# Adaptive-layer-norm block: score maxima over two PSUM banks, and projections that share the ring of the transposed scores

## What was changed

The plain scores get two pairs of neighbouring banks in place of three single banks. The matmuls of both heads for the same half of the keys fill one pair, and one reduce of VectorE over 128x2x512 takes both maxima; a pair is written again when the reduce of two pairs earlier is done. The `aux` bank is gone. A filled-in projection takes the next place in the ring of the three transposed-score banks, behind the four matmuls of its step, and the order of use is worked out for a phase (`turn_of_banks`). It waits until the exponential of the user three places back is done; the third transposed-score matmul of the next step waits until the projection is read. The last fills of the last phase, where no maxima run any more, go round the four single banks of the two pairs, and the lead-in and the tail go round seven banks as before, in another order.

```diff
@@ Phase
-        late = [(name, k) for i, name, k in self.plan if i is not None and not maxima_run(self, i)]
-        self.beside = late[1::2]
-        self.late = late
+        self.late = [(name, k) for i, name, k in self.plan if i is not None and not maxima_run(self, i)]
+        self.ring = self.turn_of_banks()
...
+    def turn_of_banks(self):
+
+        if self.by_turns:
+            return []
+        at = {i: (name, k) for i, name, k in self.plan}
+        ring = []
+        for i in range(STEPS):
+            ring += [4 * i + n for n in range(4)]
+            if i in at and at[i] not in self.late:
+                ring.append(at[i])
+        assert all(isinstance(user, int) for user in ring[-BANKS:])
+        return ring
+
+    def turn(self, user):
+
+        n = self.ring.index(user)
+        return (n - len(self.ring)) % BANKS, self.ring[n - BANKS] if n >= BANKS else None
...
-        scores = [pb(f"scores{i}", [P, HALF]) for i in range(BANKS)]
+        scores = [pb(f"scores{i}", [P, 2, HALF]) for i in range(PAIRS)]
         acc = pb("acc", [P, HALF])
-        aux = pb("aux", [P, HALF])
-
-        turns = [aux] + scores + scoresT
+
+        single = [scores[n // 2][:, n % 2, :] for n in range(2 * PAIRS)]
+        turns = scoresT + single
...
@@ bank
-            if (name, k) in ph.beside:
-                return scores[0]
-            n = sum(ph.order[name, k])
-            return turns[n % len(turns)] if ph.by_turns and name != "maxT" else aux
+            if (name, k) in ph.late:
+                return single[ph.late.index((name, k)) % len(single)]
+            if ph.by_turns:
+                return turns[sum(ph.order[name, k]) % len(turns)]
+            return scoresT[ph.turn((name, k))[0]]
...
@@ TensorE
-            def max_scores(ph, i, n):
+            def max_scores(ph, i, kh):
 
                 hp, kt = divmod(i, KT)
                 slot = (hp + 2) % RING
-                m = 4 * i + n
-                h, kh = S_ORDER[n]
-                count = 4 * KT * (GROUPS * ph.b + 2) + m
-                if (kt, n) == (0, 0):
+                pair = 2 * KT * (GROUPS * ph.b + 2) + 2 * i + kh
+                if (kt, kh) == (0, 0):
 
                     pe.wait_ge(stack_in[slot], 16 * len(BLOCKS) * (2 * ph.b + (hp + 2) // RING + 1))
 
-                wait_past(pe, scores_used, freed(m, count))
-                mm(scores[m % BANKS][:, :], q_of(slot, h)[0:STACK, kt * P:(kt + 1) * P],
-                   k_of(slot, h)[0:STACK, kh * HALF:(kh + 1) * HALF], start=True, stop=True).then_inc(scores_full, 1)
+                wait_past(pe, scores_used, pair - PAIRS + 1)
+                for h in range(2):
+                    mm(scores[kh][:, h, :], q_of(slot, h)[0:STACK, kt * P:(kt + 1) * P],
+                       k_of(slot, h)[0:STACK, kh * HALF:(kh + 1) * HALF], start=True, stop=True).then_inc(scores_full, 1)
+
+            def take_turn(ph, user):
+
+                place, prior = ph.turn(user)
+                if prior is None:
+                    wait_past(pe, exp_done, 4 * STEPS * ph.b - BANKS + place + 1)
+                elif isinstance(prior, int):
+                    wait_past(pe, exp_done, 4 * STEPS * ph.b + prior + 1)
+                else:
+                    wait_read(ph, *prior)
+                return scoresT[place]
 
             def exponents(ph, i, n):
 
                 hp, kt = divmod(i, KT)
                 slot = hp % RING
-                m = 4 * i + n
                 h, qh = T_ORDER[n]
                 if (kt, n) == (0, 0):
 
                     pe.wait_ge(max_loaded, 32 * (GROUPS * ph.b + hp + 1))
 
-                wait_past(pe, exp_done, freed(m, 4 * STEPS * ph.b + m))
-                mm(scoresT[m % BANKS][:, :], k_of(slot, h)[0:ROWS, kt * P:(kt + 1) * P],
+                mm(take_turn(ph, 4 * i + n)[:, :], k_of(slot, h)[0:ROWS, kt * P:(kt + 1) * P],
...
                 n = [(a, c) for _, a, c in ph.plan].index((name, k))
-                by_turns = ph.by_turns
-                back = len(turns) if by_turns and name != "maxT" else 1
-                if (name, k) in ph.late[1:]:
-                    back = 2
-                if (name, k) in ph.beside[:1]:
-                    pe.wait_ge(scores_used, 4 * STEPS * BATCH)
-                elif n >= back:
-
-                    wait_read(ph, *ph.plan[n - back][1:])
+                if (name, k) in ph.late:
+                    turn = ph.late.index((name, k))
+                    if turn < len(single):
+
+                        pe.wait_ge(scores_used, 2 * STEPS * BATCH)
+                    else:
+                        wait_read(ph, *ph.late[turn - len(single)])
+                elif not ph.by_turns:
+                    take_turn(ph, (name, k))
+                elif n >= len(turns):
+                    wait_read(ph, *ph.plan[n - len(turns)][1:])
...
@@ steps
-                        for n in (0, 1):
-                            max_scores(ph, i, n)
+                        max_scores(ph, i, 0)
                     if prior or i:
                         weigh_values(ph, i)
                     for n in (2, 3):
                         exponents(ph, i, n)
                     if maxima_run(ph, i):
-                        for n in (2, 3):
-                            max_scores(ph, i, n)
+                        max_scores(ph, i, 1)
...
-            pe.wait_ge(act_read, before.read("mod_rows", 3))
+            pe.wait_ge(act_read, before.read("qk", 7))
+            pe.wait_ge(dve_read, before.end()[0])
             for i in range(STEPS - 2 * KT, STEPS):
-                for n in range(4):
-                    max_scores(before, i, n)
+                for kh in range(2):
+                    max_scores(before, i, kh)
                 if i == STEPS - KT + 1:
 
-                    pe.wait_ge(act_read, before.end()[1] - 1)
-                    pe.wait_ge(dve_read, before.end()[0])
                     fill(before, "maxT", GROUPS - 1)
...
@@ ScalarE
-                    run(probs[:, i % 2, h, qh * HALF:(qh + 1) * HALF], scoresT[m % BANKS],
+                    run(probs[:, i % 2, h, qh * HALF:(qh + 1) * HALF], scoresT[ph.turn(m)[0]],
...
@@ VectorE
-            def maximum(ph, i, n):
+            def maximum(ph, i, kh):
                 hp, kt = divmod(i, KT)
-                m = 4 * i + n
-                h, kh = S_ORDER[n]
-                dve.wait_ge(scores_full, 4 * KT * (GROUPS * ph.b + 2) + m + 1)
-                col = (TT * h + kt) * 2 + kh
-                v.tensor_reduce(max_half[:, hp % 2, col:col + 1], scores[m % BANKS][:, :], AX.X,
-                                ALU.max).then_inc(scores_used, 1)
+                pair = 2 * KT * (GROUPS * ph.b + 2) + 2 * i + kh
+                dve.wait_ge(scores_full, 2 * pair + 2)
+                of_heads = max_half[:, hp % 2, :].rearrange("p (h q k) -> p h q k", h=2, k=2)
+                v.tensor_reduce(of_heads[:, :, kt, kh], scores[kh][:, :, :], AX.X, ALU.max).then_inc(scores_used, 1)
 
             def split_maxima(ph, hp, stage):
 
                 g = GROUPS * ph.b + hp + 1
                 if stage == 0:
-                    dve.wait_ge(scores_used, 32 * (g + 1))
+                    dve.wait_ge(scores_used, 2 * KT * (g + 1))
```

More of the change, by code:

```diff
@@ L63 @@
 T_ORDER = ((0, 0), (1, 0), (0, 1), (1, 1))
-S_ORDER = ((0, 0), (1, 0), (1, 1), (0, 1))
+PAIRS = 2
 NORM2_STATS = range(20, 24)
@@ L172, in phases @@
     return before, first, mid, last, after
-def freed(m, n):
-    before = 4 * STEPS - 1
-    return n - (BANKS if m >= BANKS else m + 1 + (before - m % BANKS) % BANKS) + 1
 def maxima_run(ph, i):
@@ L492, in fill @@
                 elif name == "oT":
-                    if by_turns:
+                    if ph.by_turns:
                         wait_read(ph, "norm", 0)
@@ L588, in _ @@
             weigh_values(after, 0)
-            pe.wait_ge(scores_used, 32 * GROUPS * BATCH)
+            pe.wait_ge(scores_used, 2 * STEPS * BATCH)
             for _, name, k in after.plan:
@@ L891, in steps @@
                     if maxima_run(ph, i):
-                        for n in range(4):
-                            maximum(ph, i, n)
+                        for kh in range(2):
+                            maximum(ph, i, kh)
                     if i in ph.at:
@@ L965, in _ @@
                         split_maxima(before, hp, stage)
-                for n in range(4):
-                    maximum(before, i, n)
+                for kh in range(2):
+                    maximum(before, i, kh)
             dve.wait_ge(w_split, 4)
```

## What the kernel has to compute

```python
Q, K, V = proj(Wq, bq), proj(Wk, bk), proj(Wv, bv)         # 16 heads of 16, L = 1024
scores = einsum('bhqd,bhkd->bhqk', Q, K) / sqrt(16)
probs = softmax(scores, axis=-1)
combined = probs * where(arange(L) == 0, 0.5, 1.0)
out = einsum('bhqk,bhkd->bhqd', combined, V) @ Wo.T + bo
...
def step(c, xt):                                           # over the 4 sequences
    ft = sigmoid(xt @ wf.T + c @ uf.T + bf)
    it = sigmoid(xt @ wi.T + c @ ui.T + bi)
    gt = tanh(xt @ wc.T + c @ uc.T + bc)
    return ft * c + it * gt
h = tanh(x @ wo.T + c_final @ uo.T + bo)
...
h = layernorm(x) * (1 + ca) + sa;  x = x + ga * attention(h)
h = layernorm(x) * (1 + cb) + sb;  x = x + gb * cell(h)
```

## Where the time went without the edit

| | |
|---|---|
| time, median of 3 runs | 1154.29 us (1151.01 to 1159.24) |
| profiled execution: time, span | 1154.1 us, 1152.2 us |
| TensorE matmul busy | 1053.1 us (91%) |
| VectorE busy | 881.5 us (77%) |
| ScalarE busy | 655.5 us (57%) |
| mean granted TensorE clock | 0.946 |
| maxima (1,024 reduces of 128x512) | 644.6 us, 684 ns each |
| small reduce of 128x32 to 128x16 (32 of them) | 5.8 us, 182 ns each |
| exponentials (1,024 of 128x512) | 550.9 us, 597 ns each |
| chain that ended last | PE 81%, DVE 11%, issue 3%, ACT 2%, POOL 1% |

### Its profile

The page is one execution under the profiler, slowest core; times in us unless marked ns, Lnnn a source line. Parts: engine busy times, 40 slices in busy tenths (PEclk is TensorE's granted clock), DMA queues, the critical chain, the costliest instruction groups (busy, mean ns, idle before and its releaser), DMA issues.

```text
span 1152.2 us, 19700 instructions
## 1 busy us (share of the span) xinstructions
PE 1053.1 (91%) x5888; PEld 531.1 (46%) x5888; DVE 881.5 (77%) x1649; ACT 655.5 (57%) x1226; POOL 285.6 (25%) x224
## 2 busy tenths in 40 slices
PE   1798999999998999999799999999999999997793
PEld 1654344533344444555334445555444334554682
DVE  8669797888898988776569988776788997412557
ACT  0211587677774777665455776655666777565131
POOL 7276023100042341110223441110231002103226
PEclk9975799999998999999869999999999999999797
DMA  5364013211310241111301241111211110004005
GB/s 214 92 154 86 27 31 120 85 53 36 107 42 22 88 135 48 53 53 51 105 7 29 85 139 48 53 52 53 71 29 35 60 30 2 19 20 165 36 1 201
DMA packets 58157, 78.83 MB, mean 68 GB/s; under 512 B 20801, under 2 KB 39105, under 8 KB 57025
## 3 DMA queue, kind: packets, MB, share of 16 engines
q1 hardware_dynamic: 57856, 77.11, 21.8%
q10 hardware_dynamic: 192, 0.39, 0.2%
HBM read 44.97 MB, written 27.26 MB: 63 GB/s over the span
## 4 chain that ended last, share of the span: by engine, by line
PE 81%; DVE 11%; issue 3%; ACT 2%; POOL 1%; POOLq 0%; DMA 0%; DVEq 0%; ACTq 0%
PE acc L428 22%; PE scoresT L409 20%; PE scores L395 12%; PE aux L442 5%; DVE max_half L706 4%; PE aux L444 4%; PE aux L443 4%; ACT probs L605 2%; PE aux L452 2%; PE aux L461 2%; DVE xn L752 2%; PE aux L486 2%; PE aux L454 1%; PE aux L453 1%; PE scoresT L442 1%
## 5 line engine op out<-in xcount | busy, mean ns | idle before, releaser
L706 DVE TENSOR_REDUCE max_half<-scores 128x1 f32<-128x512 f32 x1024 | 644.6, 684 | 153.0 <-PE scores L395 151.2
L605 ACT ACTIVATE probs<-scoresT 128x512 f32<-128x512 f32 x1024 | 550.9, 597 | 247.4 <-PE scoresT L409 246.5
L395 PE MATMUL scores<-stack 48*128 48x512 f32 x1024 | 293.9, 451 | 18.0 <-DVE max_half L706 17.0
L409 PE MATMUL scoresT<-stack 51*128 51x512 f32 x1024 | 290.9, 504 | 15.2 <-ACT probs L605 9.0
L428 PE MATMUL acc<-probs,v_now 128*32 128x512 f32 x2048 | 283.1, 625 | 2.4 <-ACT probs L605 1.2
L409 PEld LDWEIGHTS scoresT<-stack 51*128 51x128 f32 x1024 | 114.3, 188 | 307.0 <-ACT probs L605 243.4
L395 PEld LDWEIGHTS scores<-stack 48*128 48x128 f32 x1024 | 150.4, 197 | 73.5 <-DVE max_half L706 64.6
L428 PEld LDWEIGHTS acc<-probs,v_now 128*32 128x32 f32 x2048 | 41.3, 109 | 79.5 <-issue 73.3
L658 ACT ACTIVATE gates<-aux,cols 128x512 f32<-128x512 f32 x35 | 24.1, 689 | 75.7 <-PE aux L444 75.7
L1021 POOL TENSOR_SCALAR f_hi<-whole 128x512 fp32r<-128x512 f32 x36 | 22.4, 623 | 175.2 <-ACT whole L636 118.7
L442 PE MATMUL aux<-f_hi,w_hi 128*128 128x512 f32 x122 | 53.9, 442 | 1.4 <-POOL cell_lo L1038 1.4
(11 more groups left out here) (191 smaller groups left out, 1136.9 us busy)
## 6 DMA issues: line engine op xcount, KB each, us to landing
stack<-halves SPq DMA_DIRECT2D x378, 64.0 KB, 2.7
halves<-parts SPq DMA_DIRECT2D x32, 512.0 KB, 2.8
xn<-in_x SPq DMA_DIRECT2D x4, 1024.0 KB, 6.1
x<-in_x SPq DMA_DIRECT2D x4, 1024.0 KB, 6.7
x_spill<-x SPq DMA_DIRECT2D x3, 1024.0 KB, 3.9
pre_spill<-attn SPq DMA_DIRECT2D x12, 256.0 KB, 2.0
stack<-pre_spill SPq DMA_DIRECT2D x3, 1024.0 KB, 6.8
probs<-x_spill SPq DMA_DIRECT2D x12, 256.0 KB, 6.2
```

Source lines behind the costliest of these rows:

```text
L395: mm(scores[m % BANKS][:, :], q_of(slot, h)[0:STACK, kt * P:(kt + 1) * P], k_of(slot, h)[0:STACK, kh * HALF:(kh + 1) * HALF], start=True, ...
L409: mm(scoresT[m % BANKS][:, :], k_of(slot, h)[0:ROWS, kt * P:(kt + 1) * P], q_of(slot, h)[0:ROWS, qh * HALF:(qh + 1) * HALF], start=True, s ...
L605: run(probs[:, i % 2, h, qh * HALF:(qh + 1) * HALF], scoresT[m % BANKS], ACT.Exp).then_inc(exp_done, 1)
L706: v.tensor_reduce(max_half[:, hp % 2, col:col + 1], scores[m % BANKS][:, :], AX.X, ALU.max).then_inc(scores_used, 1)
```

## Timing with the edit

Run time went up by 1.2%.

| | before | after |
|---|---|---|
| median | 1153.97 us (11 runs, 1142.1 to 1164.8) | 1163.83 us (11 runs, 1153.8 to 1169.6) |
| ratio, 95% interval | | 1.0116 [1.0067, 1.0166] |
| profiled execution: time, span | 1154.1 us, 1152.2 us | 1168.15 us, 1166.2 us |

The account below looks back on a forecast made before the run. The prediction took the main loop as bound by TensorE, busy 91% of the span. It summed 1154.3 - 3 (lead-in) - 9 (stalls in the loop) + 3 (lost projection bank) to about 1145 us, range 1131 to 1158.

Parts of the forecast that it names:

- The lost projection bank: In the loop, the next step's third transposed-score matmul waits until the projection is read; costs 2 to 4 us in all.
- the +3 in the sum: The predicted cost in the loop of that matmul waiting for the projection's read, entered as 3 us.
- The strongest way to the other side: VectorE 0.6 us too late in each of 31 norm steps adds 19 us; the kernel ends near 1170 us.
- A slowdown of over 1%: The whole kernel slower by over 1%, given a chance of 0.10.
- More score banks and the merge: Inside the loop, four score banks for three and 0.1 us less per pair recover 8 to 10 us of stalls.
- The lead-in saves 2 to 5 us: Before the loop, cheaper merged maxima over 32 pairs on the chain save 2 to 5 us.
- A merged reduce takes 1.05 to 1.15 us: VectorE's reduce of 1,024 elements, estimated in the lead-in, takes about 1.05 to 1.15 us in place of 1.20.

## Looking back

### Why the prediction was wrong

The main cause of the slowdown: sharing the ring of three transposed-score banks with the fills (the projections and transpositions that run behind a step) makes it one deep less around each fill, and TensorE then waits for ScalarE's exponentials behind every short fill. Given to the kernel before by itself, with all banks left as they were, that wait costs 31.1 us (ratio 1.031 [1.022, 1.040]); with the shared ring made four deep, and three single score banks as before, the kernel is back at 0.998 [0.994, 1.002] of before. Differences in us are here between means brought to the same mean TensorE clock of 0.947, with the 8.05 us for 0.01 that the runs show; by them the whole change costs 12.4 us.

The mechanism, in users of the ring: without a fill, the first two transposed-score matmuls of a step need the exponentials of the second and third matmul of the step before. With a fill between, they need those of the third and fourth. The exponentials of the second half of a step end 1.6 us after their pair of matmuls began (526.81 to 528.43 in the changed kernel); the pair and the score pair behind it take TensorE 0.68 us of that, which leaves 0.9 us for the fill to cover. A projection of 1.6 us or a gate of 2.95 covers it; a transposition, which keeps TensorE for 0.17 to 0.59 us until the next matmul can start, does not. The plain scores and the weighing of the values come behind it in TensorE's program and are late with it: the score pair started at 528.57, with no wait of its own in the trace. The kernel before had the same exponentials at the same place (start us, us, what; this is the step with the transposition of the maxima):

```profile
513.83 0.49 PE L409 MATMUL scoresT<-stack 51*128 51x512 f32 x2
...
514.35 1.09 ACT L605 ACTIVATE probs<-scoresT 128x512 f32<-128x512 f32 x2 [0.59 <-PE scoresT L409]
...
514.72 0.24 PE L490 MATMUL aux<-ident_bf,max_parts 128*48 128x128 bf16 x1
...
514.89 0.61 PE L409 MATMUL scoresT<-stack 51*128 51x512 f32 x2
```

They end at 515.44, when the pair that began at 514.89 is all but done: with a ring of its own it did not need the last of them.

The steps with the transposition of the maxima grew from 2.76 to 3.26 us, those with oT and h2T by 0.3 to 0.4 us; the medians of the steps with qk projections and gates did not grow. Most of the growth of the first kind comes from the fill one step earlier, the norm (the transposition of a finished group's output): with the waits around the norm and the projections alone these steps take 3.19 us, with those around the other transpositions alone 2.89.

Point by point:

- *The lost projection bank costs 2 to 4 us (the +3 in the sum).* This is the step that failed. The prediction looked only at the third transposed-score matmul of the next step, which waits for the fill's read. That wait, given to the kernel before by itself, costs 0.5 us within about 2, as said or less. It left out that the first and second matmul move one place closer to their exponentials, and so put at nothing a wait that costs 31.1 us by itself. The rows above could have shown it: the exponentials take about 1.1 us a pair, longer than a maxT fill of 0.24 us and a score pair of 0.4 us together.
- *The strongest way to the other side was VectorE coming late in the norm steps, for 1170 us.* The outcome, 1163.8 us, lay near that time but not for that reason; the nearness is luck. (A slowdown of over 1%, which came, had been given a chance of 0.10.) In the traced group the norm was read until 526.49 and the matmul that needs it started at 526.81, and over the whole trace the transposed-score matmuls waited for such reads for 1.0 us.
- *More score banks and the merge recover 8 to 10 us in the loop.* Right in kind, too small as far as was measured: the kernel with only the waits on exponentials stands at +31.1 us and the changed one at +12.4, so the score banks and the merge (with the new lead-in, which gave 0.3 us) gave back 19 us. The steps with wo, where VectorE lagged, went from 4.20 to 3.93 us and the steps without a fill from 2.94 to 2.85. How the 19 us split is not settled: with the changed kernel's maxima taken singly it stands at +15.1, so 16 us would be the banks' and 3 the merge's, but its runs had so low a clock (0.923 to 0.935) that the plain means say 11 and 15. The gain was measured on top of the loss, not alone; what it would be without the ring's waits was not tried.
- *The lead-in saves 2 to 5 us.* The merge saved 1.0 us over the first 32 maxima there, about 2 us over all 64 (an estimate from 0.06 us a pair), and nearly all of it was given back. The chain after shows the first 32 maxima as 16 merged ones, 18.20 us against 19.23, but starting at 68.76 in place of 66.89:

```profile
68.19 0.54 PE scores L405 x2
68.76 18.20 DVE max_half L723 x16
```

  The changed lead-in holds the first score matmuls until all eight qk projections are read out, as the chain goes through ScalarE's and GpSimd's work on them. With single maxima and the same lead-in (the kernel with the shared ring four deep) the chain has them at 68.68, so the start is the lead-in's doing. The first exponential came at 107.7 us against 108.0, 0.3 us earlier.
- *A merged reduce takes 1.05 to 1.15 us.* In the lead-in they followed each other every 1.14 us, against 1.20 for two single ones, so the saving was at the small end of the estimate. The Trainium skill, "VectorE: DVE Perf Modes", in its section on the perf-mode tiers, gives this operation no faster mode from any source; the trace agrees, as twice the elements took 1.14 us instead of 0.60, and only the fixed part was saved.

The clock is not the cause. In the profiled pair it looked like one: TensorE's granted clock after the lead-in came back from its lower to its upper level at about 129 us before the change and at 160 after. These rows of before and after give us, the busy times, the granted clock, the DMA share and GB/s:

```profile
129.00:160.00 31.00, 30.58 (x168) 11.86 (x168) 30.37 (x71) 21.55 (x44) 2.05 (x2) 1.00 0.10 28
```

```profile
129.00:160.00 31.00, 31.00 (x114) 10.30 (x113) 20.36 (x40) 13.95 (x28) 2.05 (x2) 0.50 0.10 26
```

  Steps without a fill last 4.49 us in that part of the changed kernel, at 1.2 GHz, and 3.04 us in that of the kernel before, at 2.4 GHz, so the longer stretch cost some 10 us of that trace, but the kernel before had a stretch of 27 us at the lower clock near 570 us instead. Over the runs the median clocks are 0.945 (32 runs of before) and 0.947 (11 of the changed kernel), and at equal clock the difference is 12.4 us.

### What to carry to other kernels

When a second kind of user joins a ring of buffers, write down for every user whom it now waits for, the old ones too: each place the newcomer takes makes the ring one shorter for all who stand around it. Here a ring that was just deep enough for its reader (1.6 us from a pair of matmuls to the end of its exponentials) could not be shared by work of 0.2 to 0.6 us, while work of 1.6 us and more hid the wait by itself. To see what a planned sharing costs, add its waits alone to the kernel as it is: it is a change of a few lines and takes the gains out of the picture.

### What the runs showed of the hardware

The run-to-run spread of this kernel is mostly TensorE's clock: within each kernel the time follows the mean granted clock by 8.05 us for 0.01, with a correlation of -0.95 over 86 runs, and the mean ran from 0.923 to 0.957 for the kernel before. In one profile of each kernel the clock fell to its lower level at about 71 us, in the lead-in, while TensorE was waiting for VectorE's maxima, and came back some time into the loop, at about 129 us (before), 130 (only the read waits), 139 (ring four deep), 160 (changed), 178 (maxima singly) and 180 (only the exponential waits). Whether the added waits lengthen that stretch stays open: the kernel with them only around the short fills came back at about 139 us, and the one with them only around the others at 116. The Trainium skill, "TensorE: Matmul & The Clock Gate", in its section on PSUM-queue depth-cycling, tells of a kernel whose short pauses between matmul groups made the clock swing. That would fit the medians of the clock of two kernels with the waits (0.9355 in four runs with only the exponential waits and 0.935 in five with the maxima taken singly, against 0.945 before), but the changed kernel has the same waits and a median of 0.947 in eleven runs, so the runs do not show it.

VectorE's maximum out of PSUM took 1.14 us for 128x2x512 elements and 0.60 us for 128x512, start to start, where they ran back to back in the lead-in: joining two of them saved 0.06 us of 1.20.
